# Flamingo block pair: the preparation stage with biases on TensorE, rounding by 16-bit integer output and a different order of its parts

### What does this kernel compute?

```
def _fq_sym(x, axis):
    s = max(|x|, axis) / 127, at least 1e-8
    return clip(round(x / s), -127, 127) * s
# x: 1024 x 256 (4 x 256 rows), cond: 2048 x 256, 16 heads of 16
q = layernorm(x) @ Wq + bq ; k, v = split(cond @ Wkv + bkv)
q = _fq_sym(q / 4, axis=head dim) ; k = _fq_sym(k, axis=head dim) ; v = _fq_sym(v, axis=tokens)
attn = softmax(q @ k.T), rounded to 8 bits unsigned ; out = attn @ v @ Wp + bp
x = x + tanh(g) * out
# then a ternary feed-forward part: w -> clip(round(w / mean|w|), -1, 1) * mean|w|
# then layer 1: attention with normed heads, and a feed-forward part in block floating point
```

### Which lines change?

TensorE adds the key and query biases as one more matmul with a stationary matrix `first` (row 0 ones, the rest zeros). VectorE takes the maximum and multiplies straight from PSUM, and writes 16-bit integers, so that the separate passes for bias and rounding go; the three copies of a rounded query are one instruction. The value tensor is rounded in one pass. GpSimd clears `QT` before it computes the reciprocal deviations. The first two query tiles are transposed and projected inside the key loop, the weight sums are in key rounds 5 to 7, the first half of the value tensor is rounded, transposed and copied inside the query loop, and the first scores are computed before the second half is transposed. The scales of the ternary weights are computed after the first four passes of the head loop. Transposes pass the integers through as bf16 bit patterns, and ScalarE reads them as int16.

```diff
@@ gpsimd
+            po.memset(first, 0.0).then_inc(consts, 1)
             po.memset(KS, 0.0).then_inc(consts, 1)
-            po.memset(QS, 0.0).then_inc(consts, 1)
+            po.memset(QS.rearrange("p a h d -> p (a h d)").bitcast(f32), 0.0).then_inc(consts, 1)
...
+            po.memset(first[0:1, :], 1.0).then_inc(consts, 1)
...
+            po.memset(QT.rearrange("p a b -> p (a b)").bitcast(f32), 0.0).then_inc(qt_zero, 1)
             po.wait_ge(q0_var, 1)
             po.tensor_tensor(st[:, 16:24], st[:, 8:16], st[:, 128:136], op=ALU.pow).then_inc(q0_rstd, 1)
-            po.memset(QT.rearrange("p a b -> p (a b)").bitcast(f32), 0.0).then_inc(qt_zero, 1)
@@ tensor
             pe.wait_ge(ld_w0, 16)
+            pe.wait_ge(ld_rows, 32)
@@ k0_project
-                                                Wkv0[:, c, 0:D], start=(c == 0), stop=(c == NC - 1))
+                                         Wkv0[:, c, 0:D], start=(c == 0), stop=False)
+                    last = nc.tensor.matmul(bank(g % 2)[:, a * D:(a + 1) * D], first, bk0, start=False, stop=True)
@@ q0_project
+                nc.tensor.matmul(bank(4 + t % 2)[:, 0:D], first, bq0, start=False, stop=True).then_inc(q0_mm, 1)
@@ key loop, tensor
+                if g == 5:
+                    q0_columns(0)
+                    q0_columns(1)
                 if g:
                     k0_columns(g - 1)
-            pe.wait_ge(ld_wq0, 16)
-            q0_columns(0)
-            q0_project(0)
-            q0_columns(1)
-            q0_project(1)
+                if g == 6:
+                    pe.wait_ge(ld_wq0, 16)
+                    q0_project(0)
+                if g == 7:
+                    q0_project(1)
             k0_columns(NK // 2 - 1)
@@ query loop, tensor
-                pe.wait_ge(q0_qs, t + 1)
+                pe.wait_ge(q0_b, t + 1)
...
+                if t == 6:
+                    v0_columns(0)
             pe.wait_ge(tern_abs, 3)
+            pe.wait_ge(q0_b, NT)
+            nc.tensor.matmul(bank(5)[:, 0:3], ones, st[:, 0:3], start=True, stop=True).then_inc(tern_sum, 1)
...
+            pe.wait_ge(t_free, NK + NT + 2)
...
+            scores(0, 0)
+            scores(0, 1)
+            v0_columns(1)
+            for u in (1, 2):
@@ key loop, scalar
-                if g == NK // 2 - 1:
+                if g == 5:
                     q0_copy(0)
+                    q0_copy(1)
                 if g:
                     k0_copies(g - 1)
-                if g == NK // 2 - 1:
-                    q0_copy(1)
...
+                if g == 5:
+                    act.wait_ge(ld_tern, 96)
+                if g >= 5:
+                    i, w = g - 5, (w1T, w3T, w2T)[g - 5]
+                    nc.scalar.activation(view(late + 2 * TK, [HB * D]), w.rearrange("p a b -> p (a b)"), ACT.Abs,
+                                         accum_out=st[:, i:i + 1]).then_inc(tern_abs, 1)
@@ key rounds, vector
-                V.tensor_tensor(kf.rearrange("p (a n) -> p a n", a=2), bank(g % 2).rearrange("p (a n) -> p a n", a=2),
-                                bk0.unsqueeze(1).to_broadcast([P, 2, D]), op=ALU.add).then_inc(k0_b, 1)
-                link(V.tensor_reduce(amax, kf3, AX.X, ALU.max, apply_absolute_value=True))
+                link(V.tensor_reduce(amax, kp, AX.X, ALU.max, apply_absolute_value=True))
...
-                link(V.tensor_tensor(kf3, kf3, r.unsqueeze(2).to_broadcast([P, 32, HD0]), op=ALU.mult))
-                link(V.tensor_scalar(kf, kf, ROUND, -ROUND, op0=ALU.add, op1=ALU.add))
+                V.tensor_tensor(ki3, kp, r.unsqueeze(2).to_broadcast([P, 32, HD0]), op=ALU.mult).then_inc(k0_b, 1)
@@ query tiles, vector
-                V.tensor_tensor(f, bank(4 + t % 2)[:, 0:D], bq0, op=ALU.add).then_inc(q0_b, 1)
...
-                for i in range(3):
-                    last = V.tensor_scalar(QS[:, t % 2, :, 16 * i:16 * i + 16], f3, ROUND, -ROUND, op0=ALU.add, op1=ALU.add)
-                last.then_inc(q0_qs, 1)
+                V.tensor_tensor(QS[:, t % 2, :, 0:48].rearrange("p h (i d) -> p h i d", i=3),
+                                qp.unsqueeze(2).to_broadcast([P, H0, 3, HD0]),
+                                r.unsqueeze(2).unsqueeze(3).to_broadcast([P, H0, 3, HD0]), op=ALU.mult).then_inc(q0_b, 1)
                 if t:
                     v0_maximum(t - 1)
+                if t == 5:
+                    v0_round(0)
@@ values, vector
-                link(V.tensor_scalar(vT[:, j, :], vT[:, j, :], st[:, 49:50], ROUND, op0=ALU.mult, op1=ALU.add))
-                V.tensor_scalar(vint[:, j, :], vT[:, j, :], -ROUND, None, op0=ALU.add).then_inc(v0_q, 1)
+                V.tensor_scalar(vint[:, j, :], vT[:, j, :], st[:, 49:50], None, op0=ALU.mult).then_inc(v0_q, 1)
@@ head loop, vector
             least(1, 1)
+            ternary_scales()
+            dve.wait_ge(tern_s, 1)
```

More of the change, by code:

```diff
@@ L109, in build_flamingo @@
         sA = view(take(NU + 2), [NU + 2])
-        sB = view(take(NU + 2), [NU + 2])
+        first = view(take(P), [P])
         st = view(take(512), [512])
@@ L125, in build_flamingo @@
         xnT0 = view(raw_at + 3 * HB * D + NT * D, [2, NC, P])
-        QS = view(late + 8192, [2, H0, 64], bf16)
-        qf = view(late + 8192 + 1024, [2, D])
+        QS = view(late + 8192, [2, H0, 64], i16)
         vT = view(late, [NC, TK])
@@ L131, in build_flamingo @@
         Wq0 = view(late + 7168, [NC, D])
-        vint = view(on_at, [NC, TK], bf16)
+        vint = view(on_at, [NC, TK], i16)
         r2 = take(4096 + 2048 + 4096)
@@ L141, in build_flamingo @@
         kr1 = view(r2 + 9216, [512])
-        kf = view(r2 + 9728, [512])
+        ki = view(r2 + 9728, [2, 512], i16)
         kf1 = view(r2 + 6144, [2, 512])
@@ L184, in build_flamingo @@
             sem(n) for n in ("k0_mm", "k0_b", "k0_deq", "k0_hi", "k0_r1", "k0_mid", "k0_lo"))
-        q0_var, q0_rstd, q0_xn, q0_xT, q0_xTs, q0_mm, q0_b, q0_qs = (
-            sem(n) for n in ("q0_var", "q0_rstd", "q0_xn", "q0_xT", "q0_xTs", "q0_mm", "q0_b", "q0_qs"))
+        q0_var, q0_rstd, q0_xn, q0_xT, q0_xTs, q0_mm, q0_b = (
+            sem(n) for n in ("q0_var", "q0_rstd", "q0_xn", "q0_xT", "q0_xTs", "q0_mm", "q0_b"))
         v0_mm, v0_ev, v0_q = sem("v0_mm"), sem("v0_ev"), sem("v0_q")
@@ L259, in _ @@
             po.memset(st[:, 128:192], -0.5).then_inc(consts, 1)
+            po.memset(first, 0.0).then_inc(consts, 1)
             po.memset(KS, 0.0).then_inc(consts, 1)
-            po.memset(QS, 0.0).then_inc(consts, 1)
+            po.memset(QS.rearrange("p a h d -> p (a h d)").bitcast(f32), 0.0).then_inc(consts, 1)
             po.memset(st[:, 506:507], LN255).then_inc(consts, 1)
-            po.wait_ge(consts, 8)
+            po.wait_ge(consts, 9)
+            po.memset(first[0:1, :], 1.0).then_inc(consts, 1)
             po.affine_select(out=idf, in_=idf, compare_op=ALU.not_equal, fill=1.0, base=0, pattern=[[-1, P]],
@@ L379, in t_bank @@
                 return bank(6 + full[0] % 2, bf16)
-            pe.wait_ge(consts, 11)
+            pe.wait_ge(consts, 13)
             pe.wait_ge(ld_w0, 16)
+            pe.wait_ge(ld_rows, 32)
             def k0_project(g):
@@ L391, in k0_project @@
                     for c in range(NC):
-                        last = nc.tensor.matmul(bank(g % 2)[:, a * D:(a + 1) * D], ctxT[:, c, (2 * g + a) * P:(2 * g + a + 1) * P],
-                                                Wkv0[:, c, 0:D], start=(c == 0), stop=(c == NC - 1))
+                        nc.tensor.matmul(bank(g % 2)[:, a * D:(a + 1) * D], ctxT[:, c, (2 * g + a) * P:(2 * g + a + 1) * P],
+                                         Wkv0[:, c, 0:D], start=(c == 0), stop=False)
+                    last = nc.tensor.matmul(bank(g % 2)[:, a * D:(a + 1) * D], first, bk0, start=False, stop=True)
                 last.then_inc(k0_mm, 1)
@@ L410, in q0_project @@
                 for c in range(NC):
-                    last = nc.tensor.matmul(bank(4 + t % 2)[:, 0:D], xnT0[:, t % 2, c, :], Wq0[:, c, :],
-                                            start=(c == 0), stop=(c == NC - 1))
-                last.then_inc(q0_mm, 1)
+                    nc.tensor.matmul(bank(4 + t % 2)[:, 0:D], xnT0[:, t % 2, c, :], Wq0[:, c, :],
+                                     start=(c == 0), stop=False)
+                nc.tensor.matmul(bank(4 + t % 2)[:, 0:D], first, bq0, start=False, stop=True).then_inc(q0_mm, 1)
             def k0_columns(g):
@@ L444, in v0_project, with v0_columns @@
                 last.then_inc(v0_mm, 1)
+            def v0_columns(j):
+                pe.wait_ge(v0_q, j + 1)
+                for m in range(2):
+                    tb = t_bank()
+                    for k in range(8):
+                        last = nc.tensor.transpose(tb[:, k * P:(k + 1) * P],
+                                                   vint[:, j, (8 * m + k) * P:(8 * m + k + 1) * P].bitcast(bf16), idb)
+                    last.then_inc(t_full, 1)
             for t in range(NT):
@@ L451, in _ @@
```

(107 more changed lines are left out.)

### What did one profiled run look like?

How to read it: one execution, slowest core, us unless ns; L and a number is a source line. 1 busy time by engine, 2 the same in 40 slices (tenths; PEclk the granted TensorE clock), 3 DMA queues, 4 the chain that set the end, 5 groups by cost and what they waited for, 6 DMA issues and landing times.

```text
span 1110.6 us, 16562 instructions
## 1 busy us (share of the span) xinstructions
PE 928.4 (84%) x5794; PEld 598.3 (54%) x5794; DVE 885.2 (80%) x1751; ACT 645.1 (58%) x1063; POOL 172.5 (16%) x289
## 2 busy tenths in 40 slices
PE   2766777778787876879997899999999999999755
PEld 1543222234454543445555677777777777777433
DVE  5968799999999999994552578788878887888496
ACT  0558666777766866773442555555555555555533
POOL 5440011100100111011231011111111111111022
PEclk8869555578887988888998999999999999999887
DMA  4400599999999999998003000000000000000000
GB/s 152 166 1 0 98 171 171 169 182 182 180 167 169 172 181 163 183 180 221 0 1 114 1 1 1 1 1 1 1 1 1 1 1 1 1 1 1 1 10 29
DMA packets 277682, 85.37 MB, mean 77 GB/s; under 512 B 266848, under 2 KB 274272, under 8 KB 277344
## 3 DMA queue, kind: packets, MB, share of 16 engines
q1 hardware_dynamic: 273712, 78.40, 37.7%
q10 hardware_dynamic: 3888, 5.91, 1.6%
HBM read 16.14 MB, written 1.05 MB: 15 GB/s over the span
## 4 chain that ended last, share of the span: by engine, by line
PE 49%; DVE 30%; issue 9%; ACT 6%; POOL 3%; DMA 1%; ACTq 0%; DVEq 0%; POOLq 0%
DVE arena L1115 24%; PE PS L670 11%; PE PS L649 9%; PE PS L659 5%; PE PS L626 5%; PE PS L681 5%; ACT arena L784 3%; PE PS L591 2%; PE PS L597 2%; PE PS L637 2%; POOL arena L365 1%; PE PS L520 1%; PE PS L479 1%; PE PS L411 1%; DMA arena<-in_x 1%
## 5 line engine op out<-in xcount | busy, mean ns | idle before, releaser
L1115 DVE TENSOR_SCALAR_CACHE_REDUCE arena<-PS,arena 128x1024 f32<-128x1024 f32 x256 | 330.0, 1311 | 26.8 <-PE PS L479 10.4
L851 ACT ACTIVATE arena<-arena 128x2048 int16<-128x2048 f32 x128 | 256.5, 2004 | 107.4 <-POOL arena L306 107.2
L479 PE MATMUL PS<-arena 128*128 128x512 bf16 x512 | 202.5, 487 | 86.4 <-DVE arena L1115 83.9
L926 ACT ACTIVATE arena<-arena 128x512 f32<-128x512 f32 x128 | 92.6, 724 | 171.4 <-DVE arena L1269 171.4
L649 PE MATMUL PS<-arena 128*128 128x512 f32 x256 | 133.3, 603 | 0.0
L670 PE MATMUL PS<-arena 128*128 128x256 f32 x512 | 127.1, 391 | 1.3 <-ACT arena L936 1.3
L479 PEld LDWEIGHTS PS<-arena 128*128 128x128 bf16 x512 | 33.3, 103 | 169.1 <-DVE arena L1115 164.6
L670 PEld LDWEIGHTS PS<-arena 128*128 128x128 f32 x512 | 92.3, 189 | 31.4 <-ACT arena L936 21.1
L343 POOL TENSOR_TENSOR arena<-arena 128x2 f32<-128x2 f32 x64 | 44.6, 697 | 379.0 <-DVE arena L1253 379.0
L492 PEld LDWEIGHTS PS<-arena 128*128 128x128 f16 x2048 | 76.3, 101 | 49.5 <-issue 29.5
L1266 DVE SCALAR_TENSOR_TENSOR arena<-PS,arena 128x512 f32<-128x512 f32 x128 | 95.7, 748 | 2.8 <-PE PS L649 1.9
(11 more groups left out here) (171 smaller groups left out, 1332.0 us busy)
## 6 DMA issues: line engine op xcount, KB each, us to landing
arena<-in_ctxT SPq DMA_DIRECT2D x4, 512.0 KB, 10.8
arena<-arena SPq DMA_TRANSPOSE x128, 4.5
arena<-in_Wq SPq DMA_DIRECT2D x1, 2048.0 KB, 7.4
arena<-in_Wo SPq DMA_DIRECT2D x1, 2048.0 KB, 12.9
arena<-in_x ACTq DMA_DIRECT2D x1, 1024.0 KB, 9.6
arena<-in_Wg SPq DMA_DIRECT2D x1, 1024.0 KB, 5.3
arena<-in_Wu SPq DMA_DIRECT2D x1, 1024.0 KB, 7.9
arena<-in_Wd SPq DMA_DIRECT2D x1, 1024.0 KB, 11.2
```

The source lines that it names most:

```text
L479: last = nc.tensor.matmul(bank(2 * half + n), QT[:, u, :], kT[:, (u % H0) // 2, half * 1024 + n * 512:half * 1024 + (n + 1) * 512], start= ...
L851: nc.scalar.activation(e16[:, u % 4, :], nS[:, u % 2, :], ACT.Exp, bias=nb1[:, u % 2:u % 2 + 1], scale=-1.0, accum_out=sA[:, u:u + 1]).the ...
L926: nc.scalar.activation(sE[:, j % 2, :], sS[:, j % 2, :], ACT.Exp, bias=st[:, 260 + j % 4:261 + j % 4], accum_out=st[:, 264 + j % 4:265 + j ...
L1115: V.tensor_scalar(nS[:, u % 2, half * 1024:(half + 1) * 1024], PS[:, 2 * half:2 * half + 2, :].rearrange("p a b -> p (a b)"), nsq[:, u:u + ...
```

### What were the times without the change?

| | before |
|---|---|
| median of 3 runs | 1112.52 us (1110.85 to 1113.27) |
| profiled execution | 1112.51 us, span 1110.6 us |
| busy share of the span | PE 84%, DVE 80%, ACT 58%, POOL 16% |
| first `L1115` of the head loop on DVE | 118.60 us from the start of the span |
| starts of the query projections `L411` in the steady loop | 85.77, 89.90, 94.02, 98.15 us |
| granted TensorE clock, 20 to 28 / 28 to 40 / 40 to 60 / 60 to 80 / 80 to 100 us | 0.50 / 0.78 / 0.84 / 0.62 / 1.00 of full speed |

### What happened to the run time?

Faster: a run takes 1.1% less time than it did.

| | before | after |
|---|---|---|
| median | 1111.74 us (1110.85 to 1113.27) | 1100.60 us (1099.27 to 1100.81) |
| ratio, 95% interval | | 0.9893 (0.9878 to 0.9908) |
| span of the profiled execution | 1110.6 us | 1098.5 us |
| first VectorE pass of the head loop | 118.60 us | 105.47 us |
| busy share PE, DVE, ACT, POOL | 84, 80, 58, 16% | 84, 78, 59, 16% |

The kernel is 1.07% faster, about 12 us. VectorE is busy 28 us less (885.2 to 857.1 us), more than twice what the time fell, so most of this is not in the time.

What follows compares the result with a forecast made beforehand. The preparation stage was taken to bound the start of a head loop that VectorE leads without slack. Terms 7 + 1 - 1.5 + 3 - 2.7 + 8 - 3 gave 11.8 us saved, 1100.7 us; predicted 1100.5 us, range 1094 to 1108.

Steps and rivals of the forecast that it cites:

- The start: Start of preparation: with GpSimd's clearing of the query columns first, VectorE's eight normalisations shorten from 9.45 us; 7 us gained.
- The shorter first key round: Start of the key loop: the first key round gets shorter, about 1 us more gained.
- The key loop's period does not fall: Key loop: VectorE loses two passes, but the ring of GpSimd, TensorE and ScalarE keeps a round at 4.5 us.
- The 1.5 us lost in the key loop: Key loop: weight sums moved into it exceed ScalarE's gap by about 0.5 us each, 1.5 us lost.
- The hand-over to the query tiles: Between key and query loops: beginning query tiles inside the key loop saves about 3 us.
- The query loop: Query loop: projection sits in its ring; a third matmul adds about 0.45 us in six rounds, 2.7 us lost.
- The tail: After the last query copy: weight sums leave, value work overlaps; about 8 of 11.5 us go, 2 us of value copies enter the loop.
- The 1 us of scale arithmetic in the head loop: Head loop: scale arithmetic moved into it from the tail costs 1 us.
- The way to the other side: TensorE at half clock through six key and two query rounds costs 23 us against 12, about 1123 us; slower given 0.05.

### Why was the prediction right, and which of its terms were off?

**The main cause.** The kernel is about 12 us faster because two things left the path to the first head: GpSimd's clearing of the query columns, which had held up VectorE's first normalisation (6.3 us, measured by moving that one instruction in the kernel before: ratio 0.9943), and ScalarE's three weight sums (5.1 us, measured by putting them back behind the query loop of the changed kernel: ratio 0.9939 against 0.9893). Before, the matmul over the sums, which stood in TensorE's order ahead of all that leads to the first scores, waited for the last sum:

```profile
111.98 0.58 PE L461 MATMUL PS<-arena 128*128 128x3 f32 x2 [7.82 <-ACT arena L839]
```

The new arithmetic of keys and queries, which spares VectorE 19 us of busy time (885.2 to 866.0 us), is not a cause: put alone into the kernel before it made it 4.2 us slower (ratio 1.0038), and without its bias matmuls, so with the biases left out of the result, it gained nothing (ratio 1.0010, 1.0000 to 1.0020). In the changed kernel the bias matmuls cost 3.7 us (ratio 0.9860 without them), which the remaining parts, about 4 us, made good (the change without bias matmuls is 15.6 us faster than the kernel before, and 6.3 and 5.1 of that are the clearing and the sums): the shorter first key round, the earlier query tiles and the overlapped value half. Their shares are not separated. A kernel with all parts moved and the old arithmetic was not run, so what the shorter passes are worth in the new order is not known.

**The start, forecast as 7 us: held, slightly smaller.** The first of the eight normalisations had lasted 7.2 us, the others 0.4 us each, beside a clearing of 7.14 us that began 0.08 us before it. With the clearing started at 7.08 us they took 2.67 us in all, and the first key instruction came 6.57 us earlier. The Trainium skill, page "SBUF — State Buffer", section "Who interferes with whom", says that a VectorE instruction in a 2-port mode and a GpSimd instruction contend for a shared pair of ports, which the first to issue holds for its whole length while the other fully blocks. The trace agrees: 7197 ns for the blocked one, and a median of 400 ns. The same section says that VectorE work outside these modes and with at most one SBUF input does not contend. The trace agrees here too: the statistics of the rows took 0.43 us each beside the running clearing, as they had in the kernel before without it.

**The shorter first key round, forecast as 1 us: held in the trace** (1.22 us to the first subtraction). Its worth in the time is not shown: the kernel before with only the shorter passes had it too and was no faster.

**The key loop's period does not fall: held, and so the shorter passes gain nothing in the loop.** Before, VectorE ran back to back in this loop (4.2 us of work in a round of 4.5), which by itself invites the reading that it is the limit. But a second ring, a circle in which each engine waits for the one before, was just as long: from the subtraction (55.82 us) 1.2 us to TensorE's transposes, 0.65 to ScalarE's two copies (57.69), 1.8 to ScalarE's rounding, 0.8 to the next subtraction (60.32), together 4.5 us.

```profile
57.04 1.07 PE L421 MATMUL PS<-arena 128*128 128x128 bf16 x16 [1.65 <-POOL arena L292]
...
59.52 0.72 ACT L819 ACTIVATE arena<-arena 128x256 bf16<-128x256 f32 x2
```

With VectorE's passes shortened alone the round took 4.43 us.

**The 1.5 us lost in the key loop: the reason failed, and that the size agreed (1.62 us) was luck.** The prediction put the loss on the weight sums, at about 0.5 us each beyond ScalarE's gap. They cost less: two rounds with a sum took 4.65 us where one without took 4.43, so 0.22 us each, since nearly all of a sum fits into the time in which ScalarE waits for GpSimd and TensorE. Nearly all that was lost went to one round of 6.0 us in the one execution that was profiled. There TensorE had the 1.2 GHz level (granted clock 0.50 from 40 to 46 us), was busy 96% of that time, and made a projection with biases in 4.9 us (41.93 to 46.86). That is not a fixed price. Two more kernels with the same instructions up to there, the one with the two query tiles back behind the key loop and the one with the sums back behind the query loop, had the low level until about 43 us only (granted clock from 43 to 46 us 1.00 and 0.94, against 0.50 in the change), and took 4.55 and 4.97 us for this round. From the first to the fifth subtraction the three took 22.0, 20.4 and 20.6 us, the kernel before 20.1 and the changed one without bias matmuls 20.7. So the loss in this loop is between 0.3 and 2 us, depending on when the clock rises. This is the mechanism that the prediction had named as the way to a slower kernel, through six key rounds; nothing near that came. What made the clock rise earlier or later is not shown.

**The hand-over to the query tiles, forecast as 3 us: held in the trace.** The way from the seventh subtraction to the third tile's projection was 3.6 us shorter than before. With the two tiles behind the key loop again it took 12.0 us instead of 8.9, and the two key rounds that hold the tiles took no longer with them (9.08 us) than without (9.28). The gain in the time is not settled: the ratios 0.9911 and 0.9893 differ by 2.0 us, uncertain by about 3.

**The query loop, forecast as 2.7 us lost in six rounds: 2.33 us in the five rounds between the third and the eighth tile.** A round went from 4.13 to 4.56 us, and back to 4.13 without the bias matmul. VectorE's work in a round, 3.2 us before and 2.7 us after, lay below that period in both forms.

**The tail, forecast as 8 us less 2 for value copies: 5.69 us** from the eighth tile's projection to the first pass. The sums account for most of it: with them put back the head loop started 4.6 us later and the kernel took 5.1 us longer. A gain that the overlap of the first value half could have brought was partly lost: its second set of transposes waited 1.95 us for a bank that ScalarE was still copying from, and the last value projection stood behind it in TensorE's order and took 3.18 us at a granted clock of 0.57, where it took 1.94 us at full clock in the kernel with the two query tiles put back. VectorE, which needs that projection's maximum, idled 6.1 us. Whether another place for these transposes would gain it back was not tried.

**The 1 us of scale arithmetic in the head loop: about that size, but the loop's length does not show it.** Its five instructions stand between the fourth and the fifth pass and fill 0.8 us there (111.00 to 111.79). The whole loop took 385.8 us against 384.7, but it also took 385.6 us in the kernel before with the new arithmetic alone, where these instructions had not moved. The shift of the loop's start was carried through: 13.1 us earlier at its start, 12.0 at its end and at the end of the kernel.

**The way to the other side, half the clock for about 23 us more: did not come.** TensorE was at 1.00 of its clock through the query loop, 66 to 97 us. The bias matmuls cost 3.7 us in all, uncertain by about 2 (ratio 0.9860 without them), where another 12 us would have been needed to turn the sign.

### What carries over to other kernels?

An engine that runs back to back in a loop is the limit only if no other ring has the same period: add up each ring from the trace, one transfer to the next, before work is moved off the busy engine onto one that sits in the other ring. Look for single instructions far longer than their siblings of the same line (here 7197 ns against a median of 400): they point to a neighbour that can be moved, and such a move was worth 6.3 us, and the arithmetic alone a loss. Work that waits for little and is needed late, like the clearing and the sums, belongs where its engine idles ahead of the path. And before a slow round of one trace is put down to the change, look at the same round in other kernels that run the same instructions up to there: here it took 6.0, 4.97 and 4.55 us.

### What did the runs show of the hardware that was not expected?

In the overlaps of VectorE and GpSimd told here the one that starts second is the one that takes longer, and this changed sides with the instruction order. Before, in the key loop, GpSimd's subtraction mostly kept its 1.16 us and VectorE's multiplication of two SBUF operands took up to 1.39 us instead of 0.69; after, VectorE reads one operand from PSUM and keeps 0.69 us, and GpSimd's subtraction took 1.60 us in the rounds in which VectorE's dequantisation (two SBUF operands) began just before it, and 1.09 otherwise:

```profile
51.17 0.69 DVE L1070 TENSOR_TENSOR arena<-arena 128x512 f32<-128x512 int16 x1 [2.24 <-POOL arena L293]
51.21 1.60 POOL L291 TENSOR_TENSOR arena<-arena 128x512 f32<-128x512 f32 x1
```

A VectorE instruction on 16 columns, 0.18 us elsewhere, took 2.87 us beside a GpSimd instruction of 4.51 us in the first rounds of the query loop (in the kernel before the same happened, with 2.49 us):

```profile
68.37 4.51 POOL L302 TENSOR_TENSOR arena<-arena 128x2048 f32<-128x2048 f32 x1
...
70.04 2.87 DVE L1098 TENSOR_SCALAR arena<-arena 128x16 f32<-128x16 f32 x1
```

It cost nothing there, since that round kept its 4.55 us. A 16-bit integer written by VectorE from a float32 product needed no separate rounding pass and cost 0.69 us for 512 columns, as the float32 form did; transposed as bf16 patterns and read by ScalarE as int16 it took the same 1.02 us per copy as bf16.
